# Local attention of a macaron block: PV as products over 64 keys, Newton's iteration on VectorE

## What was changed

PV takes all 64 keys of a window of 32 queries in one product, starts its own PSUM region, and no longer adds to one; the two halves are now two pairs of heads' indices. For odd windows the 64 keys stand in V as they are; for even windows SyncE's queue copies V into a new buffer Vs, six DMAs a tile (two of 128 KB and four of 64 KB), with the blocks paired anew. The output rows lie in another order, and Wo is loaded in that order by four DMAs in place of one. Newton's iteration runs on VectorE right after the guess: one iteration of second order and one of third order, seven operations in place of twelve on GpSimd; the factor 3/8 that the third-order form leaves out is put into the rotation tables and into the variance of the layer norm. To make room, three bias vectors of the last attention are loaded late, into the buffer of a feed-forward weight, and onehotT shares another.

```diff
-NEWTON = 11
+NEWTON = 6
...
+        Vs = sb("Vs", [P, 2, PAIRS, DH])
...
                 at = Counts(c)
+                pair_values(sp, at, 0)
                 for n in range(NT):
+                    if on(n + 1):
+                        pair_values(sp, at, n + 1)
                     shift_tile(sp, at, n)
...
+            sp.wait_ge(sem("unit_out"), Counts(1).group(NG - 5, "unit_out"))
+            for i, name in enumerate(("L1_attn_b_o", "L1_attn_ln_g", "L1_attn_ln_b")):
+                sp.dma_start(at_bias[:, i, :], W[name].partition_broadcast(P)).then_inc(sem("late_loaded"), 16)
...
+        def pair_values(sp, at, n):
+
+            to, done = Vs, sem("values_paired")
+            sp.wait_ge(sem("v_kept"), at.part(n, "v_kept", 1))
+            if n or at.macaron:
+                sp.wait_ge(sem("attended"), at.part(n - 1, "attended"))
+            for e in range(2):
+                even, odd = DH * e, DH * e + WIN
+                sp.dma_start(to[even:even + WIN, :, :, :], V[n % 3][even:even + WIN, :, :, :]).then_inc(done, 16)
+                sp.dma_start(to[odd:odd + WIN, 1, :, :], V[n % 3][odd:odd + WIN, 0, :, :]).then_inc(done, 16)
+                back = V[(n if starts_batch(n) else n - 1) % 3]
+                sp.dma_start(to[odd:odd + WIN, 0, :, :], back[odd:odd + WIN, 1, :, :]).then_inc(done, 16)
+
...
-            sp.dma_start(wo[i][:, :, :], W["Wo"][of, :, :].rearrange("(c p) f -> p c f", p=P)).then_inc(s, 16)
+            rows = W["Wo"][of, :, :].rearrange("(x i e d) f -> x e d i f", x=2, i=4, e=2)
+            for e in range(2):
+                for x in range(2):
+                    r0 = DH * (e ^ x)
+                    sp.dma_start(wo[i][r0:r0 + DH, 4 * e:4 * e + 4, :], rows[x, e, :, :, :]).then_inc(s, 16)
...
             def attend(n, half):
 
-                for i in range(4):
-                    for blk in range(-1, 4):
+                for i in (2 * half, 2 * half + 1):
+                    for w in range(BLK):
                         for x in range(2):
-                            s = half ^ x
-                            if blk % 2 != s or (blk < 0 and starts_batch(n)):
-                                continue
-                            p = 4 * x + i
-                            q0, q1 = max(WIN * blk, 0), min(WIN * blk + NWIN, P)
                             for e in range(2):
-                                r0 = DH * e + WIN * s
-                                v = V[(n if blk >= 0 else n - 1) % 3]
-                                first = half == 0 and i == 0 and blk == min(
-                                    k for k in range(-1, 4) if k % 2 == s and not (k < 0 and starts_batch(n)))
-                                mm = pe.matmul(bank[OUT_BANK[x]][DH * e:DH * e + DH, P * i + q0:P * i + q1],
-                                               v[r0:r0 + WIN, blk // 2 % 2, p, :], pT[r0:r0 + WIN, p, q0:q1],
-                                               start=first, stop=half == 1, skip_group_check=True)
-                mm.then_inc(sem("attended" if half else "half_attended"), 1)
+                                p, r0, o0 = 4 * x + i, DH * e, DH * (e ^ x)
+                                v = V[n % 3] if w % 2 else Vs
+                                rows = WIN if w == 0 and starts_batch(n) else NWIN
+                                mm = pe.matmul(bank[OUT_BANK[e]][o0:o0 + DH, P * i + WIN * w:P * i + WIN * w + WIN],
+                                               v[r0:r0 + rows, w // 2, p, :],
+                                               pT[r0:r0 + rows, p, WIN * w:WIN * w + WIN],
+                                               start=True, stop=True, skip_group_check=True)
+                if half:
+                    mm.then_inc(sem("attended"), 1)
 
...
+                    pe.wait_ge(sem("values_paired"), at.paired(o))
...
-                    pe.wait_ge(sem("half_attended"), part(o, "half_attended"))
...
+            def rsqrt(s):
+
+                n0 = NEWTON * (at.step(s) - 1)
+                dve.tensor_tensor(rt[:, :], rn[:, :], rn[:, :], ALU.mult).then_inc(sem("newton"), 1)
+                dve.wait_ge(sem("newton"), n0 + 1)
+                dve.scalar_tensor_tensor(rt[:, :], rt[:, :], -0.5, ss[:, :], ALU.mult, ALU.mult).then_inc(
+                    sem("newton"), 1)
+                dve.wait_ge(sem("newton"), n0 + 2)
+                dve.scalar_tensor_tensor(rn[:, :], rt[:, :], 1.5, rn[:, :], ALU.add, ALU.mult).then_inc(
+                    sem("newton"), 1)
+                dve.wait_ge(sem("newton"), n0 + 3)
+                dve.tensor_tensor(rt[:, :], rn[:, :], rn[:, :], ALU.mult).then_inc(sem("newton"), 1)
+                dve.wait_ge(sem("newton"), n0 + 4)
+                dve.tensor_tensor(rt[:, :], rt[:, :], ss[:, :], ALU.mult).then_inc(sem("newton"), 1)
+                dve.wait_ge(sem("newton"), n0 + 5)
+                dve.scalar_tensor_tensor(rt[:, :], rt[:, :], -10.0 / 3.0, rt[:, :], ALU.add, ALU.mult).then_inc(
+                    sem("newton"), 1)
+                dve.wait_ge(sem("newton"), n0 + 6)
+                dve.scalar_tensor_tensor(rn[:, :], rt[:, :], 5.0, rn[:, :], ALU.add, ALU.mult).then_inc(
+                    sem("rnorm"), 1)
+
...
-                    dve.tensor_scalar(ss[:, 32:33], mv[:, 1:2], LN_EPS, None, ALU.add).then_inc(sem("unit_var"), 1)
+                    dve.tensor_scalar(ss[:, 32:33], mv[:, 1:2], LN_EPS, 64.0 / 9.0, ALU.add, ALU.mult).then_inc(
+                        sem("unit_var"), 1)
...
+                dve.wait_ge(sem("guessed"), at.step(s))
+                rsqrt(s)
...
-            def rsqrt(s):
-                n0 = NEWTON * (at.step(s) - 1)
-                pool.wait_ge(sem("guessed"), at.step(s))
-                for i in range(3):
-                    if i:
-                        pool.wait_ge(sem("newton"), n0 + 4 * i)
-                    pool.tensor_tensor(rt[:, :], rn[:, :], rn[:, :], ALU.mult).then_inc(sem("newton"), 1)
-                    pool.wait_ge(sem("newton"), n0 + 4 * i + 1)
-                    pool.tensor_tensor(rt[:, :], rt[:, :], ss[:, :], ALU.mult).then_inc(sem("newton"), 1)
-                    pool.wait_ge(sem("newton"), n0 + 4 * i + 2)
-                    pool.tensor_scalar(rt[:, :], rt[:, :], -0.5, 1.5, ALU.mult, ALU.add).then_inc(sem("newton"), 1)
-                    pool.wait_ge(sem("newton"), n0 + 4 * i + 3)
-                    pool.tensor_tensor(rn[:, :], rn[:, :], rt[:, :], ALU.mult).then_inc(
-                        sem("newton" if i < 2 else "rnorm"), 1)
-
...
-                rsqrt(s)
...
+    third = f(0.375)
     tabs = [np.concatenate([a, b], -1) for a, b in (
-        (f(8.0) * cos * scale, f(8.0) * cos * scale), (-f(8.0) * sin * scale, f(8.0) * sin * scale),
-        (cos * inv, cos * inv), (-sin * inv, sin * inv))]
+        (f(3.0) * cos * scale, f(3.0) * cos * scale), (-f(3.0) * sin * scale, f(3.0) * sin * scale),
+        (third * cos * inv, third * cos * inv), (-third * sin * inv, third * sin * inv))]
```

More of the change, by code:

```diff
@@ L85, in step, with paired @@
         return self.macaron * STEPS + s - FIRST_STEP + 1
+    def paired(self, n):
+        return 96 * (self.macaron * NT + n + 1)
     def shifted(self, n):
@@ L169, in build @@
         quarter = flat(turn2[:, :, :, :, :])[:, 256:256 + P]
-        LOADS = 16 * 22
+        LOADS = 16 * 19
         stt = sb("stt", [P, TILES, 6])
@@ L178, in build @@
         wrT = sb("wrT", [P, NE])
-        bias = sb("bias", [P, 4, D])
+        bias = sb("bias", [P, D])
+        at_bias = w1[0][:, 0:3 * D].rearrange("p (a f) -> p a f", f=D)
         kvT = sb("kvT", [P, D])
@@ L190, in build @@
         onehot = sb("onehot", [P, 4, NE])
-        onehotT = sb("onehotT", [NE, 4, P], BF16)
+        onehotT = w1[1][0:NE, 0:2 * P].bitcast(BF16).rearrange("p (a t) -> p a t", t=P)
         stackc = sb("stackc", [P, 4])
@@ L236, in sync_program @@
             sp.dma_start(raw_r[0:NE, :], W["L1_ffn_w_router"]).then_inc(ld, 16)
-            for i, name in enumerate(("L0_attn_b_out", "L1_attn_b_o", "L1_attn_ln_g", "L1_attn_ln_b")):
-                sp.dma_start(bias[:, i, :], W[name].partition_broadcast(P)).then_inc(ld, 16)
+            sp.dma_start(bias[:, :], W["L0_attn_b_out"].partition_broadcast(P)).then_inc(ld, 16)
             sp.dma_start(erank[:, :], maskc[:, 2 * NWIN:2 * NWIN + NE]).then_inc(ld, 16)
@@ L272, in shift_tile @@
             sp.dma_start(z[0:1, :], row).then_inc(sem("shifted%d" % (n % 2)), 16)
+        def pair_values(sp, at, n):
[9 more added lines that the diff above has]
+                sp.dma_start(to[odd:odd + WIN, 0, :, :], back[odd:odd + WIN, 1, :, :]).then_inc(done, 16)
         zero_row = const[1:2, 384 + 4 * TPB * DH:384 + 4 * TPB * DH + HALF]
-        AW = 4
+        AW = 7
         def load_attention_weights(sp, layer):
@@ L913, in linear_dve @@
                 xs = X[:, bass.ds((TPB + 1) * b + 1, TPB), :]
-                dve.tensor_tensor(xs, xs, bias[:, 0, :].unsqueeze(1).broadcast_to([P, TPB, D]), ALU.add)
```

(8 more changed lines are left out.)

## What the kernel has to compute

```python
q = l2norm(q) * qs                       # t / max(norm(t), 1e-12)
k = l2norm(k) * ksc
q = q * cos * scale + rotate_half(q) * sin * scale
k = k * cos * inv + rotate_half(k) * sin * inv
...
bk2, bv2 = (look(bk), look(bv))          # the window before and the window itself: 64 keys
mask = (it < jb) | (it > jb + w) | (jb == -1)
sim = jnp.einsum('bhwie,bhwje->bhwij', bq, bk2) * QK_SCALE   # QK_SCALE = 8
sim = jnp.where(mask, -jnp.finfo(sim.dtype).max, sim)
attn = jax.nn.softmax(sim, -1)
out = jnp.einsum('bhwij,bhwje->bhwie', attn, bv2)
...
return out @ Wo
```

## Baseline

| what | value |
|---|---|
| time, median of 3 runs | 4271.39 us (4270.29 to 4294.26) |
| the profiled execution: time, span | 4271.83 us, 4270.1 us |
| granted TensorE clock, mean | 0.966 |
| busy: TensorE, VectorE, ScalarE, GpSimd | 3979.8 (93%), 3063.2 (72%), 2757.2 (65%), 2741.1 us (64%) |
| TensorE, PV (L404) / scores (L386), records | 29952 / 24576 |
| one step, from one start of L404 at 1001.54 to the next at 1019.59 us | 18.05 us |
| chain of waits from 1000 to 1020 us | TensorE alone, L404 17.0% of it, L386 7.1% |
| DMA traffic over the span | 53.61 MB, mean 13 GB/s |

### Profiler output for the unedited kernel

How to read it: one execution, slowest core, us unless ns; L and a number is a source line. 1 busy time by engine, 2 the same in 40 slices (tenths; PEclk the granted TensorE clock), 3 DMA queues, 4 the chain that set the end, 5 groups by cost and what they waited for, 6 DMA issues and landing times.

```text
span 4270.1 us, 161845 instructions
## 1 busy us (share of the span) xinstructions
PE 3979.8 (93%) x70897; PEld 2546.2 (60%) x70897; DVE 3063.2 (72%) x5220; ACT 2757.2 (65%) x4940; POOL 2741.1 (64%) x3746
## 2 busy tenths in 40 slices
PE   5999999999999999669999999999999997799985
PEld 3666666666666666546666666666666664333333
DVE  5777777777777777377777777777777764677745
ACT  3767676767677777147677777767676763266662
POOL 5877777777777777378877777777777762100000
PEclk8999999999999999889999999999999998699997
DMA  3000000000000000000000000000000000000000
GB/s 86 5 5 25 9 5 25 10 25 5 10 25 10 25 5 10 22 2 5 10 25 10 25 5 10 25 10 5 25 10 5 5 5 1 0 1 1 1 1 10
DMA packets 75308, 53.61 MB, mean 13 GB/s; under 512 B 48472, under 2 KB 71400, under 8 KB 72944
## 3 DMA queue, kind: packets, MB, share of 16 engines
q1 hardware_dynamic: 74608, 43.28, 3.6%
HBM read 35.93 MB, written 1.05 MB: 9 GB/s over the span
## 4 chain that ended last, share of the span: by engine, by line
PE 76%; DVE 12%; ACT 4%; issue 4%; POOL 3%; SPq 0%; DVEq 0%; POOLq 0%; DMA 0%; ACTq 0%
PE psum L339 13%; PE psum L404 8%; PE psum L350 8%; PE psum L361 8%; PE psum L423 7%; PE psum L386 5%; DVE turn L635 4%; PE psum L415 4%; PE psum L503 3%; PE psum L1243 3%; PE psum L1231 3%; PE psum L493 3%; PE psum L486 3%; DVE den L672 2%; PE psum L1233 1%
## 5 line engine op out<-in xcount | busy, mean ns | idle before, releaser
L635 DVE TENSOR_TENSOR turn<-psum,ropes 128x512 f32<-128x512 f32 x1536 | 946.7, 674 | 81.7 <-POOL qkr L736 52.2
L743 POOL TENSOR_TENSOR turn<-turn 128x1024 f32<-128x1024 f32 x384 | 903.6, 2376 | 8.2 <-DVE turn L635 8.0
L522 ACT ACTIVATE sq<-psum 128x512 f32<-128x512 f32 x768 | 455.5, 593 | 545.9 <-PE psum L339 545.9
L339 PE MATMUL psum<-wqkv,xT 128*128 128x512 f32 x1536 | 771.1, 625 | 8.7 <-DVE turn L635 6.5
L736 POOL TENSOR_TENSOR qkr<-turn,rn 128x1024 f32<-128x1024 f32 x384 | 727.2, 1914 | 1.0
L770 POOL TENSOR_TENSOR scratch<-scratch,rden 128x1024 f32<-128x1024 f32 x192 | 365.3, 1903 | 468.9 <-DVE rden L675 468.9
L404 PEld LDWEIGHTS psum<-scratch,V 32*64 32x64 f32 x29952 | 547.0, 132 | 183.0 <-issue 181.2
L404 PE MATMUL psum<-scratch,V 32*64 32x64 f32 (+1 forms) x29952 | 592.9, 222 | 6.7 <-issue 4.5
L361 PEld LDWEIGHTS psum<-ident,qkr 128*128 128x128 f32 x3072 | 325.8, 141 | 336.0 <-ACT kT L531 155.8
L361 PE MATMUL psum<-ident,qkr 128*128 128x128 f32 x3072 | 462.7, 283 | 11.7 <-POOL qkr L736 11.6
L350 PE MATMUL psum<-wqkv,xT 128*64 128x512 f32 x1536 | 415.4, 619 | 50.9 <-DVE turn L635 50.6
(11 more groups left out here) (186 smaller groups left out, 6250.1 us busy)
## 6 DMA issues: line engine op xcount, KB each, us to landing
wqkv<-in_L_ffn_Wqkv_dram SPq DMA_DIRECT2D x12, 1536.0 KB, 6.7
wo<-in_L_ffn_Wo_dram SPq DMA_DIRECT2D x12, 512.0 KB, 7.4
zs<-Y SPq DMA_DIRECT2D x192, 31.8 KB
w<-in_L_ffn_W_dram SPq DMA_DIRECT2D x12, 341.0 KB
zs<-Y SPq DMA_DIRECT2D x168, 0.2 KB
w<-in_L_ffn_W_dram SPq DMA_DIRECT2D x12, 128.0 KB
rope<-in_shape_consts_dram SPq DMA_DIRECT2D x1, 1024.0 KB
X<-in_L_attn_x_dram SPq DMA_DIRECT2D x2, 512.0 KB
```

The source lines that it names most:

```text
L339: pe.matmul(bank[b][:, :], xT[:, n // TPB % 2, bass.ts(n % TPB, P)], wqkv[n // TILES % 2][:, INNER * w:INNER * w + INNER].rearrange("p (h ...
L522: act.activation(sq[:, q // 2, q % 2, :, :], bank[QK_BANK[q]][:, :].rearrange("p (h d) -> p h d", d=RH), ACT.Square).then_inc(sem("squared ...
L635: e = dve.tensor_tensor(dst, src, tab.unsqueeze(1).broadcast_to([P, HEADS, RH]), ALU.mult)
L743: pool.tensor_tensor(t1, t1, turn2[:, w, :, :, :].rearrange("p a h d -> p (a h d)"), ALU.add).then_inc(sem("added"), 1)
```

## On the chip

Run time went down by 1.6%.

The changed kernel takes 4211.13 us (median of 4 runs, 4206.65 to 4211.81) against 4271.01 us: a ratio of 0.984, 95% interval 0.9813 to 0.9867. It is faster by 1.6%, where 4% was forecast. The profiled execution has a span of 4209.6 us.

The account below looks back on a forecast made before the run. The prediction took TensorE to bound the macaron stages: from 4271.01 us, PV's saving of 220 us, less 50 us lost to VectorE's work and late copies, gave 4,100 us, range 3,980 to 4,200.

Parts of the forecast that it names:

- the direction: Whole kernel: the change makes it faster; 88% faster by over 1%, 7% within 1%, 5% slower by over 1%.
- PV's saving: Macaron stages: a shorter PV on TensorE saves 1.15 us a tile, times 192 tiles, 220 us.
- VectorE's work, 14.5 us against TensorE's 16.9: Macaron step after the change: VectorE's busy time with Newton against TensorE's new time, so VectorE is seldom the limit.
- the 0.8 us between the end of the second rotation and V's projection: Before V's projection: slack of VectorE's second rotation in the old kernel, said to be gone once PV is shorter.
- The middle of 0.63 and 1.69 us: PV's saving a tile, taken as 1.15 us, between the old price a record and the scores' price.
- the old 19.9: PV before the change: 19.9 ns a record; at this price PV takes 2.55 us and saves 0.63 a tile.
- the scores' 11.6: Scores' products over 64 partitions: 11.6 ns a record; at this price PV takes 1.49 us and saves 1.69.
- nearly all of the span: The two macaron stages' part of the kernel's time, in which TensorE was said to set the time.
- The 50 us: Macaron stages: loss set against PV's saving, for VectorE's added Newton work and late copies into Vs together.
- GpSimd does not bind: Macaron steps: GpSimd is not the limit; Newton leaving it shortens its chain but not the sum.
- Newton's price: VectorE in each step: seven operations of about 0.2 us, an estimated 1.5 us.
- the copies into Vs: Half a megabyte a tile, with most of a step to land; should wait only behind weight loads and vectors.

## Afterwards

### Why the direction was right and the size was wrong

The forecast was 4,100 us, 3,980 at the least and 4,200 at the most; it is 4,211. In what follows an ordinary step is one that is not a layer's beginning, a gate step is one with the first part of a feed-forward group, and the blocks are the two macaron blocks.

**Main cause.** PV got shorter by 0.90 us a tile, but within a step it is not the longest way from the scores to V's projection. That way runs over VectorE: the maxima, the centring, the first rotation, the softmax's sum, the second rotation, 6.61 us in an ordinary step of the changed kernel (maxima at 1003.73, V's projection at 1010.34). TensorE had come there after 7.34 us before the change (998.87 to 1006.21), so 0.73 us is all that a shorter PV can give, and that is what these steps gave: a typical gate step went from 17.95 to 17.22 us. The medians over all steps with the first, with the last and with no part of a feed-forward group are the same 7.34 and 6.61 us. In the step after GELU ScalarE reloads its table for the exponential (1.28 us), the sum waits for it, and the way takes 7.62 us, before (840.17 to 847.79) and after: 18.22 us in both kernels, no gain. Shown by the run in which the second rotation was put ahead of the softmax's sum, with no less work (one GpSimd addition was moved to fit, and its share is not known): V's projection came 6.44 us after the maxima, a typical gate step took 17.05 us, so that all 0.90 us arrived, and PV was back on the chain of waits with 12.3%. That kernel took 0.9651 of the kernel before in place of 0.984, but not all of this is the main cause: the ordinary steps gained 46.7 us on the whole change, 22.3 of it after GELU, and the layers' beginnings, told below, 38.0.

**The step that failed.** The prediction credited PV's saving, put at 1.15 us, in full in each of 192 steps, 220 us; all ordinary steps together gave 98.0. It had added up VectorE's work, 14.5 us against TensorE's 16.9, and concluded that VectorE is seldom the limit. A sum over a step says nothing about a segment of it. It even named the 0.8 us between the end of the second rotation and V's projection and said that the slack would be gone, but did not make it the bound of the saving: 0.73 us could pass and not 1.15, and for the step after GELU the trace of before already showed TensorE waiting for the rotation there. The timeline of the kernel before in that step, the table's load, the softmax's sum (L672) and V's projection (L350), with the idle time ahead of each:

```profile
842.70 1.28 ACT L545 ACT_TABLE_LOAD   x1
...
845.09 1.22 DVE L672 TENSOR_REDUCE den<-scratch 128x16 f32<-128x1024 f32 x1 [0.87 <-ACT scratch L545]
...
847.79 1.08 PE L350 MATMUL psum<-wqkv,xT 128*64 128x512 f32 x4 [0.21 <-DVE turn L635]
```

**The price of PV.** The middle of 0.63 and 1.69 us, 1.15, was too high: 0.90 us, 17.8 ns a record, is near the old 19.9 and far from the scores' 11.6. Times 190 intervals that is 171 us and not 220, before any cap. The blocks are also not nearly all of the span, as the prediction says: they take 3,300 of 4,270 us, 77%. The sum goes by tiles and doesn't suffer from it.

**The beginning of a layer, not foreseen.** Its two steps went from 20.27 and 17.32 us to 21.88 and 19.80, which costs 41 us in ten layers, over 40% of what the other steps gave. Not Newton's 1.6 us on VectorE does it, but what Newton releases: GpSimd's multiplication of q and k, now ready early, runs when VectorE begins to scale the rotation tables for the new layer, and the first scaling operation takes 2.02 us in place of 0.41. TensorE then waits 2.19 us for the first rotation and 1.50 for the second and runs at half clock behind that. With GpSimd made to wait for the scaling, the whole change otherwise, the first of these waits was 0.18 us, the second still 1.50, the steps took 20.27 and 17.48 us and the kernel 0.9711 of the kernel before. With the scaling left out in later layers they took 18.22 and 17.31 us; with Newton moved alone and the old PV, 21.89 and 18.91. The same collision costs little in another order: with the second rotation ahead of the softmax's sum the first scaling operation still takes 1.90 us, and the steps take 20.58 and 17.31. The 50 us that the prediction set aside for VectorE's work and late copies come near the 41 lost here, but by luck: it named neither this place nor this cause.

**GpSimd does not bind: wrong once PV is short.** The prediction gave Newton's leaving GpSimd no time. With PV changed and Newton left on GpSimd, the gate step rose to 18.48 us, since the multiplication behind Newton came late, and the kernel took 0.9963. Newton moved alone gave 1.0009. The two halves give next to nothing singly and 1.6% together.

**What held.** The direction, though not on PV alone, as the prediction had it, since PV alone gave 0.4%; Newton's price (seven operations from 1016.09 to 1017.67 us, 1.58 us against the estimated 1.5), which in ordinary steps falls into time that VectorE had waited for TensorE (with Newton moved alone they kept 15.34, 17.99, 18.21 and 18.05 us); and the copies into Vs: from 332 to 1440 us TensorE was idle ahead of their products for 0.8 us in all, and no wait of it names a transfer.

### What to carry to other kernels

Before a shorter piece of an engine's list is credited in full, measure the other way to the next point where the engines meet: from the last common event (here the scores) to the next join (here V's projection) along each engine, and credit at most the difference. A new order of the same work can be worth more than less work: the second rotation ahead of the softmax's sum, with one GpSimd operation moved to fit, brought more in the blocks (84.6 us, 3243.3 to 3158.7, of which 38.0 at the layers' beginnings) than the whole change (57.0). And moving a small operation to another engine changes when its successor starts; look at what that successor will run beside.

### What the runs showed of the hardware

A GpSimd operation and a VectorE operation with two operands from SBUF did not overlap. The scaling operation of 128x256, 0.41 us by itself, begun at 829.40, ended at 831.42, 0.28 us after GpSimd's two multiplications (to 831.14); it was so at all ten layers' beginnings (2.02 to 2.04 us). In the kernel before it was GpSimd that paid (timeline of the kernel before):

```profile
857.63 2.91 POOL L779 TENSOR_SCALAR off<-mv,rn 128x1 f32<-128x1 f32 x1
857.65 2.76 DVE L619 TENSOR_TENSOR ropes<-rope,qks 128x256 f32<-128x256 f32 x8
```

A GpSimd operation on one column took 2.91 us, as long as the eight scaling operations; 0.26 us is usual for it. The Trainium skill, page "SBUF — State Buffer", section "SBUF: two separate sides", says of the port pair which the two engines share that whoever starts first "gets the pair for the whole instruction; the other fully blocks", and counts VectorE operations with two SBUF inputs among those that take it. Both traces agree that the other one is blocked, with 2.02 and 2.91 us. Who came first they do not settle: in the second GpSimd's operation has the earlier start, by 0.02 us, and ends last, behind all eight of VectorE's. Beside VectorE's rotations, which read PSUM and SBUF, GpSimd lost nothing: in the changed kernel the 192 additions that ran beside them took 2375 ns in the median, the 192 others 2372.

TensorE's clock fell at every layer's beginning of the changed kernel. The busy times and the granted clock of two stretches (us; busy time of TensorE, its weight loads, VectorE, ScalarE and GpSimd; clock, DMA share, GB/s):

```profile
840.00:846.00 6.00, 5.58 (x16) 2.16 (x16) 5.93 (x10) 2.26 (x4) 5.84 (x3) 0.50 0.43 93
1034.00:1040.00 6.00, 6.00 (x147) 3.66 (x146) 4.85 (x14) 1.93 (x4) 4.02 (x4) 1.00 0.02 4
```

In the first, behind waits of 2.19 and 1.50 us, the clock is at the lower level, 1.2 GHz, and the eight transposes (L388) take 1.97 us against 1.09 in an ordinary step at 2.4 GHz. The Trainium skill, page "TensorE: Matmul & The Clock Gate", Part 1, has these two levels and lays them to how busy the array has lately been; the trace agrees. With GpSimd made to wait for the scaling, the waits there were 0.18 and 1.50 us and the clock behind them 1.00 (832 to 838 us), as it was in the kernel before (862 to 874 us). So one operation held up by 1.6 us cost 4.1 us in two steps. The clock also moved the rest of the span in stages that no edit touches: the rest took 950.1 us in the kernel that leaves out the scaling in later layers and 966.3 with the whole change, and a hundred microseconds early in the full-attention stage, before the clock has settled high, were granted 0.73 and 0.54 (that kernel's window, then that of the whole change):

```profile
3525.00:3625.00 100.00, 93.01 (x402) 37.65 (x402) 70.01 (x63) 44.00 (x80) 8.82 (x9) 0.73 0.00 1
```

```profile
3587.00:3687.00 100.00, 92.90 (x321) 37.40 (x322) 59.69 (x54) 34.24 (x62) 6.40 (x6) 0.54 0.00 0
```

From the last maxima to the end the kernel that leaves out scaling took 752.0 us, 182 of them at the lower level, the kernel before 760.8 with 192, the whole change 769.8 with 226. Ten to twenty microseconds of a run's time are decided there, which is why the steps of the blocks, and not the totals alone, carry the comparisons above.
